# A graph layer whose bank copies move, whose last two products run in column halves, and whose inverse roots go to GpSimd

### Which function is being tuned?

```python
mask = (adj > 0).astype(x.dtype)
deg = jnp.sum(mask, axis=1, keepdims=True)
agg = mask @ x / jnp.maximum(deg, 1.0)
combined = jnp.concatenate([x @ W_self + b_self, agg @ W_nb + b_nb], axis=-1)
y = x + jax.nn.relu(combined @ W_comb + b_comb)
m = jnp.mean(y, axis=-1, keepdims=True)
v = jnp.var(y, axis=-1, keepdims=True)
return (y - m) / jnp.sqrt(v + 1e-5)
```

### What does the change do?

Three copies out of the shared bank (`copy_z` 13, 14, 15) stood behind the conversions of units 7, 8 and 9; they now stand behind the conversions of units 5, 6 and 7. In the last stage the last four units of the products Q3 and Q6 are multiplied in two halves of 256 columns; the first half ends in the product's own bank and the second in another bank, and weight products of single tiles stand between the halves. The post-additions are split the same way. The inverse roots of all stages are computed by GpSimd with `pow` and an exponent of -0.5; before, VectorE did them, by Newton steps on a bit pattern in the first three stages and by ScalarE's square root, a reciprocal and a Newton step in the last.

```diff
+        def rest(j):
+            return aux if j == Q3 else q[Q7]
+
+        def end_bank(i):
+
+            return (q[Q4], q[Q2], q[Q1], q[Q5])[i % 4]
...
+            def root(batch, tiles, done):
+
+                nc.gpsimd.tensor_scalar(ve[:, tiles], mv[:, tiles, 1], EPS, None, ALU.add).then_inc(newton, 1)
+                pool.wait_ge(newton, 3 * batch + 1)
+                nc.gpsimd.tensor_tensor(r[:, tiles], ve[:, tiles], power_set[:, tiles], ALU.pow).then_inc(newton, 1)
+                nc.gpsimd.tensor_scalar(minus[:, tiles], mv[:, tiles, 0], -1.0, None, ALU.mult).then_inc(newton, 1)
+                pool.wait_ge(newton, 3 * batch + 3)
+                nc.gpsimd.tensor_tensor(shift[:, tiles], minus[:, tiles], r[:, tiles], ALU.mult).then_inc(done, 1)
+
+            nc.gpsimd.memset(power_set[:], -0.5).then_inc(half_set, 1)
+            pool.wait_ge(half_set, 1)
+            for g in range(G - 1):
+                pool.wait_ge(mv_ready, 8 * (g + 1))
+                if g > 0:
+                    pool.wait_ge(o_ready, 2 * T * g)
+                root(g, slice(0, 2 * T), norm_ready)
+            for n, tiles in enumerate((slice(0, 4), slice(4, 6), slice(6, 8))):
+                pool.wait_ge(mv_ready, 8 * (G - 1) + tiles.stop)
+                if n == 0:
+                    pool.wait_ge(o_ready, 2 * T * (G - 1))
+                root(G - 1 + n, tiles, shift_ready)
...
             def normalise(batch, tile, i):
                 act.wait_ge(norm_ready, batch + 1)
                 nc.scalar.activation(z[:, tile, :], z[:, tile, :], ACT.Identity,
-                                     bias=shift[:, i:i + 1], scale=r[:, 3, i:i + 1]).then_inc(o_ready, 1)
+                                     bias=shift[:, i:i + 1], scale=r[:, i:i + 1]).then_inc(o_ready, 1)
...
-            def deviation(j):
-                act.wait_ge(mv_ready, 8 * (G - 1) + 2 * j + 2)
-                nc.scalar.activation(std[:, 2 * j:2 * j + 2], mv[:, 2 * j:2 * j + 2, 1], ACT.Sqrt,
-                                     bias=eps[:]).then_inc(std_ready, 1)
-
             def normalise_last(j, i):
-                act.wait_ge(shift_ready, j + 1)
+                act.wait_ge(shift_ready, max(j, 1))
...
             for u in range(2, U):
                 split_hi(u)
                 convert(u)
-            copy_z(13)
+                if u >= 5:
+                    copy_z(AHEAD + u - 5)
             convert(U)
-            copy_z(14)
             convert(U + 1)
...
-                else:
-
-                    act.wait_ge(eps_set, 1)
-                    nc.scalar.activation(std_first[:], eps[:], ACT.Sqrt, bias=eps[:]).then_inc(root_set, 1)
...
+            def store_last(j):
+                act.wait_ge(o_ready, 2 * T * (G - 1) + 2 * (j + 1))
+                act.dma_start(out[j // 2, G - 1, :, 2 * (j % 2):2 * (j % 2) + 2, :],
+                              z[:, tile0(G - 1, j):tile0(G - 1, j) + 2, :]).then_inc(stored, 16)
+
+            for j in range(2):
+                normalise_last(j, 0)
+                normalise_last(j, 1)
+                store_last(j)
+            normalise_last(2, 0)
+            normalise_last(2, 1)
+            store_last(2)
             normalise_last(3, 1)
...
+            def post_fifth(g):
+                dve.wait_ge(q_done, PRODUCTS * g + Q7 + 1)
+                dve.wait_ge(post_done, POSTS * g + 4)
+                nc.vector.tensor_tensor(c_t[:, 0, 0, :], c_t[:, 0, 0, :], q[Q7][:], ALU.subtract).then_inc(post_done, 1)
...
+            def posts_q3(half):
+
+                n = slice(D * half, 2 * D)
+                last = rest(Q3)[:, 0:D] if half else q[Q3][:]
+                dve.wait_ge(q_half, 2 * half + 1)
+                nc.vector.tensor_tensor(c_t[:, 1, 1, n], c_t[:, 1, 1, n], last, ALU.add).then_inc(post_done, 1)
+                if half:
+                    nc.vector.tensor_tensor(c_t[:, 0, 1, n], c_t[:, 0, 1, n], last, ALU.add).then_inc(post_done, 1)
+                else:
+                    nc.vector.tensor_tensor(c_t[:, 0, 1, n], last, copied[:, 2, :], ALU.subtract).then_inc(post_done, 1)
+
+            def post_q6(half):
+                n = slice(D * half, 2 * D)
+                last = rest(Q6)[:, 0:D] if half else q[Q6][:]
+                dve.wait_ge(q_half, 2 * half + 2)
+                dve.wait_ge(post_done, POSTS * (G - 1) + 7 + 3 * half)
+                nc.vector.tensor_tensor(c_t[:, 1, 1, n], c_t[:, 1, 1, n], last, ALU.add).then_inc(post_done, 1)
+
+            def pre_last(j):
+                for i in range(2):
+                    tile = 2 * j + i
+                    at = tile0(G - 1, j) + i
+                    dve.wait_ge(w_tile, tile + 1)
+                    dve.wait_ge(rdeg_ready, G)
+                    nc.vector.scalar_tensor_tensor(out=z[:, at, :], in0=end_bank(tile)[:, 0:D],
+                                                   scalar=rdeg[:, tile:tile + 1], in1=z[:, at, :],
+                                                   op0=ALU.mult, op1=ALU.add).then_inc(pre_ready, 1)
...
             def row_stats(g, j):
                 dve.wait_ge(res_ready, 4 * g + j + 1)
+                if g > 0:
+                    dve.wait_ge(norm_ready, g)
...
-            def root(batch, tiles, n_mv):
...
-            def invert_std(j, tiles):
...
-                    root(g - 1, slice(0, 2 * T), 8 * g)
                 invert_deg(g)
                 posts_first(g)
                 if g < G - 1:
                     operands(U * (g + 1) + 1)
-                posts_second(g)
                 if g < G - 1:
-                    post_last(g)
+                    posts_second(g)
 
             g = G - 1
-            for j in range(4):
-                pre(g, j, tail_bank(j))
-                residual(g, j)
-                if j == 1:
-                    post_last(g)
-                if j > 0:
-                    invert_std(j - 1, slice(2 * j - 2, 2 * j))
-                row_stats(g, j)
-            invert_std(3, slice(7, 8))
+            post_fifth(g)
+            posts_q3(0)
+            pre_last(0)
+            residual(g, 0)
+            row_stats(g, 0)
+            post_q6(0)
+            pre_last(1)
+            residual(g, 1)
+            row_stats(g, 1)
+            posts_q3(1)
+            pre_last(2)
+            residual(g, 2)
+            post_q6(1)
+            row_stats(g, 2)
+            pre_last(3)
+            residual(g, 3)
+            row_stats(g, 3)
+            dve.wait_ge(shift_ready, 3)
             tile = z[:, tile0(g, 3), :]
-            nc.vector.tensor_scalar(tile, tile, mv[:, 6, 0:1], r[:, 3, 6:7], ALU.subtract, ALU.mult).then_inc(end_ready, 1)
+            nc.vector.tensor_scalar(tile, tile, mv[:, 6, 0:1], r[:, 6:7], ALU.subtract, ALU.mult).then_inc(end_ready, 1)
...
+            def product_half(u, j, half):
+                n = slice(D * half, D * (half + 1))
+                bank = rest(j)[:, 0:D] if half else q[j][:, n]
+                for k in range(UNIT):
+                    for part in range(2):
+                        last = nc.tensor.matmul(bank, st[:, u, part, LEFT[j], k, :],
+                                                ring[:, (U * (G - 1) + u) % SLOTS, k, RIGHT[j], n].bitcast(F8),
+                                                start=(half == 1 and u == U - 4 and k == 0 and part == 0),
                                                 stop=(u == U - 1 and k == UNIT - 1 and part == 1))
                 return last
...
-            for j in (Q5, Q7, Q3, Q6):
+            for j in (Q5, Q7):
                 for u in range(U - 4, U):
-                    if j == Q6 and u == U - 2:
-                        w_pair(g, 1, tail_bank(1))
                     last = product(g, u, j)
                 last.then_inc(q_done, 1)
-                if j == Q3:
-                    pe.wait_ge(post_done, POSTS * g + 5)
-                    w_pair(g, 0, tail_bank(0))
-            pe.wait_ge(post_done, POSTS * g + 7)
-            w_half(g, 2, tail_bank(2), 0)
-            w_half(g, 3, tail_bank(3), 0)
-            pe.wait_ge(post_done, POSTS * (g + 1))
-            w_half(g, 2, tail_bank(2), 1).then_inc(w_done, 1)
-            w_half(g, 3, tail_bank(3), 1).then_inc(w_done, 1)
+
+            def w_end(j, tile, c):
+                at = (2 * (j % 2) + tile % 2) * P
+                return nc.tensor.matmul(end_bank(tile)[:, 0:D], c_t[:, c, j // 2, at:at + P], wn[:, c, :],
+                                        start=(c == 0), stop=(c == KD - 1))
+
+            def w_tiles(j):
+                for tile in (2 * j, 2 * j + 1):
+                    w_end(j, tile, 0)
+                    w_end(j, tile, 1).then_inc(w_tile, 1)
+
+
+            for u in range(U - 4, U):
+                last = product_half(u, Q3, 0)
+            last.then_inc(q_half, 1)
+            pe.wait_ge(post_done, POSTS * g + 5)
+            w_tiles(0)
+            for u in range(U - 4, U):
+                last = product_half(u, Q6, 0)
+            last.then_inc(q_half, 1)
+            w_tiles(1)
```

(62 more changed lines are left out.)

### What does the profiler show before the change?

How to read it: one execution, slowest core, us unless ns; L and a number is a source line. 1 busy time by engine, 2 the same in 40 slices (tenths; PEclk the granted TensorE clock), 3 DMA queues, 4 the chain that set the end, 5 groups by cost and what they waited for, 6 DMA issues and landing times.

```text
span 289.1 us, 3393 instructions
## 1 busy us (share of the span) xinstructions
PE 263.7 (91%) x1219; PEld 144.2 (50%) x1219; DVE 214.7 (74%) x481; ACT 180.3 (62%) x155; POOL 0.7 (0%) x6
## 2 busy tenths in 40 slices
PE   7998999996099999999999999999999998999950
PEld 4786844452055445555544455554444554544640
DVE  1079899999970397599988646898785569893694
ACT  2474999977856377655567866655787656516023
POOL 0000000000000000000000000000000000000000
PEclk9999999999579999999999999999999999999996
DMA  7999999986796569999776899998749997001113
GB/s 267 413 415 418 417 376 337 366 298 284 291 352 235 202 190 402 330 333 339 294 258 254 290 357 374 362 367 311 282 202 317 355 350 282 5 2 74 73 37 109
DMA packets 13697, 81.09 MB, mean 280 GB/s; under 512 B 1648, under 2 KB 2032, under 8 KB 5488
## 3 DMA queue, kind: packets, MB, share of 16 engines
q1 hardware_dynamic: 11952, 76.68, 71.2%
q10 hardware_dynamic: 1728, 4.20, 3.7%
HBM read 76.68 MB, written 4.19 MB: 280 GB/s over the span
## 4 chain that ended last, share of the span: by engine, by line
PE 59%; DVE 24%; ACT 6%; DMA 5%; issue 4%; ACTq 0%; DVEq 0%
PE q L723 44%; PE aux L767 5%; DMA adj_sb<-adj_t 5%; DVE st L456 4%; ACT ring L292 3%; DVE ring L483 3%; PE q L767 2%; DVE st L451 2%; PE q L716 2%; PE aux L716 2%; DVE acc L472 2%; DVE acc L481 2%; ACT z L330 1%; DVE z L415 1%; PE aux L701 1%
## 5 line engine op out<-in xcount | busy, mean ns | idle before, releaser
L723 PE MATMUL q<-ring,st 128*128 128x512 fp8e3 x896 | 197.3, 379 | 1.9 <-DVE ring L488 1.8
L292 ACT ACTIVATE ring<-adj_sb,step_bias 128x2048 uint8<-128x2048 int32 x64 | 126.3, 1997 | 51.6 <-DMA adj_sb<-adj_t 35.5
L723 PEld LDWEIGHTS q<-ring,st 128*128 128x128 f16 x896 | 87.1, 98 | 106.2 <-DVE ring L488 2.7
L472 DVE TENSOR_TENSOR acc<-acc,ring 128x1024 uint16<-128x1024 uint16 x28 | 19.2, 687 | 24.2 <-ACT ring L292 24.2
L483 DVE TENSOR_TENSOR ring<-ring 128x768 int32<-128x768 int32 x32 | 30.4, 951 | 0.1
L488 DVE TENSOR_TENSOR ring<-ring,neg 128x512 int32<-128x512 int32 x32 | 22.1, 692 | 3.4
L716 PE MATMUL q<-ws,scratch 128*128 128x256 f32 x104 | 23.1, 381 | 0.7 <-ACT ws L354 0.7
L767 PE MATMUL aux<-wn,scratch 128*128 128x256 f32 x96 | 23.0, 382 | 0.3 <-DVE z L537 0.3
L716 PEld LDWEIGHTS q<-ws,scratch 128*128 128x128 f32 x104 | 19.6, 190 | 3.7 <-ACT ws L354 1.1
L767 PEld LDWEIGHTS aux<-wn,scratch 128*128 128x128 f32 x96 | 18.0, 190 | 4.8 <-DVE z L537 1.7
L326 ACT ACTIVATE scratch<-q 128x512 f32<-128x512 f32 x12 | 7.1, 593 | 19.8 <-PE q L723 19.8
(11 more groups left out here) (91 smaller groups left out, 168.6 us busy)
## 6 DMA issues: line engine op xcount, KB each, us to landing
adj_sb<-adj_t SPq DMA_DIRECT2D x64, 1024.0 KB, 6.9
scratch<-x_t SPq DMA_DIRECT2D x8, 512.0 KB, 7.4
x_flat<-x_rows SPq DMA_DIRECT2D x8, 512.0 KB, 8.5
out<-z ACTq DMA_DIRECT2D x6, 512.0 KB, 2.6
out<-z ACTq DMA_DIRECT2D x3, 256.0 KB, 2.0
ring<-w_self SPq DMA_DIRECT2D x1, 512.0 KB, 3.7
ring<-w_nb SPq DMA_DIRECT2D x1, 512.0 KB, 5.7
bc<-b_comb ACTq DMA_DIRECT2D x1, 128.0 KB, 5.1
```

Of the source, the lines that this page charges most:

```text
L292: nc.scalar.activation(ring[:, v % SLOTS, k, 0:4, :], adj_sb[:, n % ADJ, :, :], ACT.Sigmoid, bias=step_bias[:], scale=STEP).then_inc(conv_ ...
L472: nc.vector.tensor_tensor(lanes, lanes, slot[:, :, 2:4, :].bitcast(U16), ALU.add).then_inc(summed, 1)
L723: last = nc.tensor.matmul(q[j][:], st[:, u, part, LEFT[j], k, :], ring[:, (U * g + u) % SLOTS, k, RIGHT[j], :].bitcast(F8), start=(u == 0 ...
```

### What were the times without the change?

| | us |
|---|---|
| median of 3 runs | 293.23 (291.36 to 296.22) |
| the profiled execution | 290.88 |
| its span in the profile | 289.1 |
| TensorE matmul busy (PE) | 263.7 (91%) |
| VectorE busy (DVE) | 214.7 (74%) |
| ScalarE busy (ACT) | 180.3 (62%) |
| GpSimd busy (POOL) | 0.7 (0%) |
| 60 to 75 us: PE busy, clock granted to TensorE | 9.52, 0.91 |
| 75 to 90 us: PE busy, clock granted to TensorE | 11.08, 0.75 |
| 90 to 240 us: PE busy | 149.54 |

### What happened to the run time?

The kernel now needs 3.9% less time.

The changed kernel takes 280.99 us (median of 4 runs, 280.38 to 282.58) where the kernel before, with one more run, takes 293.38 us (median of 4 runs, 291.36 to 296.22). The ratios and intervals of this document leave out runs in a slower state (here the 296.22 us of the kernel before, further on the longest run of one kernel), while the medians count every run. The ratio is 0.961, with a 95% interval of 0.954 to 0.968: it is faster by 3.9%, some 11.5 us. The profiled execution took 280.38 us, with a span of 278.3 us, 10.8 us less than the span before.

The account below looks back on a forecast made before the run. TensorE was taken to bound the kernel, waiting for ScalarE where the copies act, then nearly always busy up to the last products. 11.3 - 2.5 + 1.9 = 10.7 us, from 293.2 to 282.5 us, between 278.0 and 287.0.

Parts of the forecast that it names:

- 11.3 us won at the copies: At unit 5's products: TensorE's idle time and the slowed matmuls behind it leave the path, some 11.3 us.
- 2.5 given back: At the first stage boundary: TensorE newly waits for the conversion ahead of the copies and one unit's operands, 2.5 us.
- 1.9 won in the tail: In the tail: column halves let VectorE finish earlier, against a slower last root on GpSimd; some 1.9 us gained.
- Its main mechanism: Where the copies act: TensorE waits for ScalarE; copying behind unit 5's conversions takes some 11.3 us off the path.
- TensorE's idle 9.40 us: Before unit 5's products: operands ready at 69.1 us, TensorE idle until 78.92, the copy standing behind unit 7's conversions.
- the slow product behind them: The product released after the idle time: eight matmuls take 3.73 us, the lowered clock costing another 1.9 us.
- the post-addition that ended at 107.1 us: At the first stage boundary: taken as VectorE's last, with TensorE reaching the next stage's products right after it.
- an earlier start carries through to the tail: From the copies to the last products: TensorE is nearly always busy, so an earlier start carries through.
- The way to fail that it named: At every boundary: TensorE waits again, power takes several microseconds; about 290 us. Ending within 2% was given 0.11.
- statistics that end 2.6 us behind TensorE: In the tail: column halves let VectorE finish three tile pairs earlier, about 2.6 us behind the last product, before 5.8.
- a root of 2.5 us: In the tail: the last inverse root on GpSimd, priced by no row, put at 2.5 us; before 1.2.
- the other roots leave VectorE off the path: All inverse roots but the last: moved off VectorE, outside the path, with no gain counted.

Follow-up runs that it names:

- light loads: The changed kernel with loads 18 to 31 of adj cut to half their bytes, order of the change kept: 277.08 us, ratio to before 0.951.
- the reordered kernel: The changed kernel with three bank copies ahead of unit 9's second half conversion, four first-stage post-additions ahead of unit 9's operands; full loads: 280.03 us, 0.957 to before.

### Why was the prediction right, point by point?

The change made the kernel faster, 293.4 to 281.0 us, mainly because three bank copies no longer stand behind ScalarE's later conversions. With these copies moved and nothing else changed, the kernel took 283.3 us against 292.4 for the kernel before in the same set of runs, a ratio of 0.971 (0.964 to 0.978); that is three quarters of the whole change's gain (ratio 0.961). In the traces the stretch in which these copies act became 6.9 us shorter, with the copies alone 6.8, and the tail gave another 3.2. The prediction said 282.5 us, as 11.3 us won at the copies, 2.5 given back and 1.9 won in the tail. Its main mechanism was the right one; the clock behind the new wait and the roots' place in the tail were left out, three sizes were off, and they nearly cancelled, which is luck.

- It said that TensorE's idle 9.40 us, and the slow product behind them, would leave the path: 11.3 us. Measured up to the start of unit 5's products, and counted from the same earlier instruction: 11.37 us. In the kernel before, the granted clock was 0.59 from 76 to 84 us, at the end of that idle time and behind it, and eight matmuls took 3.73 us; in the kernel after it is 1.00, and eight take 1.89. The Trainium skill, page "TensorE: Matmul & The Clock Gate", section "What's actually happening", says that an idle TensorE falls to half its clock and gets the full one back by activity. The trace agrees with that rule.

- It said that 2.5 us would come back as a wait for VectorE's post-additions at the first stage boundary. The wait came, at a post-addition, with 2.50 us and 0.16 more; that the 2.5 was met is luck, since it was worked out from no row. **The term was mis-sized: 4.5 us came back.** What was left out is the clock: behind the new wait the granted clock fell again (means of 0.90 and 0.89 over 16 us), and 36 matmuls took 9.63 us where they take 7.94 without the drop. The prediction also took the post-addition that ended at 107.1 us for the last one of the kernel before; the trace has another behind it, up to 107.87 us.

- It put the wait down to what ScalarE and VectorE have to do first. This was only half of it. With the copies and posts put ahead of the next conversion and its operands, the wait vanished, but TensorE then waited for operands further on, and of 4.6 us gained at the boundary 1.4 were left three weight pairs later (280.0 us in all, 0.957 of the kernel before, the change 0.961). With the order of the change kept and fourteen loads cut to half their bytes, the wait shrank to 0.44 us and the kernel took 277.1 us (0.951). With both, TensorE had no wait there and the kernel took 275.8 us (0.947). So the transfers set the pace behind the boundary: from 100 to 108 us the DMA engines were busy all the time, moving 395 GB/s. Loads that arrived in time for a late TensorE do not all arrive in time for an early one.

- It said that an earlier start carries through to the tail. It did: from the next stage's first weight pair to the last stage's fifth post-addition it takes 150.0 us before and after. The way to fail that it named, a TensorE that waits again at every boundary, came at the first boundary alone; between there and the tail TensorE's waits are 1.3 us in all, before 1.6.

- It gave the tail 1.9 us, from statistics that end 2.6 us behind TensorE in place of 5.8, and a root of 2.5 us in place of 1.2. **The term was mis-sized: the tail gave 3.2 us.** The statistics end 2.3 us behind TensorE, GpSimd's root takes 1.8 us, and the end from the start of the last scaling on is 0.4 us shorter. No run shows a root of 2.5 us. And the column halves, to which the prediction gave the whole step from 5.8 to 2.6, bring only a part of it: with them and the old roots, the statistics ended 3.7 us behind TensorE.

- It held that the other roots leave VectorE off the path. This is true of the first three stages: with the roots back on VectorE the stretches ahead of the tail stayed within 0.5 us of the change's. In the tail it is wrong. VectorE sets the end there, and three of its roots stood between its statistics. With the products undivided and the power kept, the tail was 22.9 us, 1.25 shorter than before; with the halves kept and the old roots, 22.2, 1.94 shorter; with both, 20.9. The Trainium skill, page "GPSIMD Engine Reference", section "When to use GPSIMD", gives elementwise add, multiply and maximum on a tile to VectorE, with GpSimd about twice as slow for two inputs. No run here times one operation on both engines. The last link, of other operations, grew by 0.5 us, from 1.22 us on ScalarE and VectorE to 1.76 on GpSimd; but the roots taken off VectorE, the engine that sets the end, let its statistics end 1.5 us sooner (4.28 us behind TensorE with undivided products, before 5.76).

Too little counted as given back (2.0 us) and too little as won in the tail (1.3 us) came close to cancelling. Another 0.6 us of the span is a start-up that differed between the two profiles; with the copies alone, an edit that acts only later, it was shorter by 0.9 us, so it isn't shown to belong to the change. The profiled execution before, 290.88 us, was shorter than each of the four timed runs (291.36 to 296.22 us), which may be why the spans show 10.8 us and the ratio 11.5; what the longer runs lose is open.

### What carries over to other kernels?

Where an in-order engine both empties a bank and prepares later work, put the emptying ahead of the later preparation, and price the stall with the slower matmuls behind it. Then ask what an earlier TensorE meets next: here 4.5 of 11.4 us came back at the next stage boundary, and a better order brought in 1.4 of them, where loads that leave out half their bytes, a probe and no remedy, brought in 3.9. In a tail, a link that is slower on an idle engine can still pay, if it frees the engine whose work sets the end.

### What did the runs show of the hardware?

By the profile, GpSimd's power costs by the columns per partition: 1.67 us for 128x8, 1.04 for 128x4 and 0.72 for 128x2, while its multiply of 128x8 by 128x8 took 0.20 us. Halving the columns of a matmul cost nothing in time: sixteen of 256 columns start 1.74 us ahead of the next work (257.17 to 258.91 us in the kernel after), where eight of 512 take 1.73 in the chain of before. A wait of 2.50 us of TensorE was followed by a lowered clock. One of 0.44 us with light loads was not, and neither were those of 0.81 and 1.85 us in the reordered kernel, whose granted clock was 1.00 from 90 to 120 us.
